# Sparse stages of layers 2 and 3: rows gathered by a list of source tokens per slot, and the third context's transforms moved to the end of layer 1's stage

## The edit

In layers 2 and 3 (GATHERED) the tokens are stored to DRAM in their order, and a new class Listing turns the slot numbers into a list, for each slot the token that belongs in it and the row where its result goes: bf16 one-hot matrices of place and block, 16 products into one bank, and small VectorE, ScalarE and GpSimd operations. GpSimd then gathers one block per indirect DMA from the stored tokens straight into xs. The first group of blocks is one block, the second is three, and all others are four as before. The shared expert of layer 3 copies its U bank out with ScalarE instead of reading it in VectorE's product. Layer 1 still scatters. In all three stages the weight of a token is applied when the two results are added to X, in sixteen operations, and no longer to a block's result. The transforms of the third context move from layer 2's stage to the end of layer 1's. The 14 warming products before the first turn stay in layer 1 alone.

```diff
-ROW = D + 2
+ROW = D + 1
 BLOCKS = {"L1f": 31, "L2f": 23, "L3f": 22}
+GATHERED = {"L1f": 0, "L2f": 23, "L3f": 22}
+COLLECTED = ()
+SCATTERED = [layer for layer in BLOCKS if GATHERED[layer] < BLOCKS[layer]]
+ROUND = 1.5 * 2.0 ** 23
...
+class Listing:
+    def __init__(self, nc, m, call, blocks, ps):
+        self.nc, self.m, self.n, self.ps = nc, m, blocks, ps
+        def sb(name, shape, dt=F32):
+            return m.ctx.enter_context(nc.sbuf_tensor(f"{name}_l{call}", shape, dt))
+        self.ahead, self.block_of, self.place_in = sb("ahead", [S, 16]), sb("block_of", [S, 16]), sb("place_in", [S, 16])
+        self.iotab = sb("iotab", [S, 128], BF16)
+        self.at_place = sb("at_place", [S, 16, 128], BF16)
+        self.in_block = sb("in_block", [S, 16, blocks], BF16)
+        self.scaled = sb("scaled", [S, 16, 3, blocks], BF16)
+        self.listed = sb("listed", [128, 3, blocks])
+        self.empty_row, self.row = sb("empty_row", [128, blocks]), sb("row", [128, blocks])
+        self.source, self.source_i = sb("source", [128, blocks]), sb("source_i", [128, blocks], I32)
+        self.result_i = sb("result_i", [128, blocks], I32)
+        (self.constants, self.blocks_known, self.lows_scaled, self.batches_scaled, self.places_known, self.inverted,
+         self.sources_ready, self.results_ready) = (
+            m.tally(f"listing_{x}") for x in ("constants", "blocks_known", "lows_scaled", "batches_scaled",
+                                              "places_known", "inverted", "sources_ready", "results_ready"))
...
+    def split(self, dve, slot, steps):
+        nc, m, n = self.nc, self.m, self.n
+        steps.done(dve, nc.vector.tensor_scalar(self.ahead[:], slot[:], -63.75, 1.0 / 128.0, ALU.add, ALU.mult))
+        steps.done(dve, nc.vector.tensor_scalar(self.ahead[:], self.ahead[:], ROUND, None, ALU.add))
+        steps.done(dve, nc.vector.tensor_scalar(self.block_of[:], self.ahead[:], -ROUND, None, ALU.add))
+        nc.vector.tensor_tensor(self.in_block[:], bcast_mid(m.w("iota128")[:, 0:n], 16), bcast_last(self.block_of[:], n),
+                                ALU.is_equal).then_inc(self.blocks_known.sem, self.blocks_known.by(1))
+        steps.done(dve, nc.vector.scalar_tensor_tensor(out=self.place_in[:], in0=self.block_of[:], scalar=-128.0,
+                                                       in1=slot[:], op0=ALU.mult, op1=ALU.add))
+        dve.wait_ge(self.constants.sem, self.constants.at(1))
+        for g in range(16):
+            t = nc.vector.tensor_scalar(self.at_place[:, g, :], self.iotab[:], self.place_in[:, g:g + 1], None,
+                                        ALU.is_equal)
+            if g % 4 == 3:
+                t.then_inc(self.places_known.sem, self.places_known.by(1))
+
+    def scale_lows(self, act):
+        nc, m = self.nc, self.m
+        act.wait_ge(self.blocks_known.sem, self.blocks_known.at(1))
+        nc.scalar.activation(self.scaled[:, :, 1, :], self.in_block[:], ACT.Copy, scale=m.w("numbers")[:, 0:1])
+        nc.scalar.activation(self.scaled[:, 0:8, 2, :], self.in_block[:, 0:8, :], ACT.Copy)
+        nc.scalar.activation(self.scaled[:, 8:16, 2, :], self.in_block[:, 8:16, :], ACT.Copy, scale=2.0
+                             ).then_inc(self.lows_scaled.sem, self.lows_scaled.by(1))
+
+    def scale_batches(self, pool):
+        pool.wait_ge(self.blocks_known.sem, self.blocks_known.at(1))
+        for k in range(2):
+            gs = slice(8 * k, 8 * k + 8)
+            t = self.nc.gpsimd.tensor_tensor(self.scaled[:, gs, 0, :], self.in_block[:, gs, :],
+                                             bcast_last(self.m.w("iota16")[:, 0:8], self.n), ALU.mult)
+        t.then_inc(self.batches_scaled.sem, self.batches_scaled.by(1))
+
+    def invert(self, pe):
+        pe.wait_ge(self.lows_scaled.sem, self.lows_scaled.at(1))
+        pe.wait_ge(self.batches_scaled.sem, self.batches_scaled.at(1))
+        for g in range(16):
+            if g % 4 == 0:
+                pe.wait_ge(self.places_known.sem, self.places_known.at(g // 4 + 1))
+            t = self.nc.tensor.matmul(self.ps, self.at_place[:, g, :], self.scaled[:, g, :, :].rearrange("p x j -> p (x j)"),
+                                      start=(g == 0), stop=(g == 15))
+        t.then_inc(self.inverted.sem, self.inverted.by(1))
+
+    def number_sources(self, dve, steps):
+        nc = self.nc
+        batch, low = self.listed[:, 0, :], self.listed[:, 1, :]
+        dve.wait_ge(self.inverted.sem, self.inverted.at(1))
+        steps.done(dve, nc.vector.tensor_copy(self.listed[:].rearrange("p x j -> p (x j)"), self.ps))
+        steps.done(dve, nc.vector.scalar_tensor_tensor(out=self.source[:], in0=batch, scalar=128.0, in1=low,
+                                                       op0=ALU.mult, op1=ALU.add))
+        nc.vector.tensor_copy(self.source_i[:], self.source[:]).then_inc(self.sources_ready.sem, self.sources_ready.by(1))
...
+    if DIRECT:
+        GROUPS = [range(0, 1), range(1, 4)] + GROUPS[1:]
+    group = {j: q for q, js in enumerate(GROUPS) for j in js}
+    last_of = {js[-1]: q for q, js in enumerate(GROUPS)}
+    next_group = {js[min(1, len(js) - 1)]: q + 1 for q, js in enumerate(GROUPS[:-1])}
...
+            if DIRECT:
+                sp.dma_start(m.dram["tokens"].rearrange("(b t) d -> t b d", t=S), source[:]
+                             ).then_inc(rows_stored.sem, rows_stored.by(16))
...
+            if DIRECT < NB:
+                sp.wait_ge(scattered.sem, scattered.at(16 * 12))
+                sp.wait_ge(last_scattered.sem, last_scattered.at(16 * 4))
+            for q in slots_loaded:
...
-            nc.gpsimd.tensor_copy(rows_out[:, :, :, D].bitcast(I32), m.w("numbers").rearrange("p (k b) -> p k b", k=2)
-                                  ).then_inc(numbered.sem, numbered.by(1))
-            pool.wait_ge(m.slots_set, 48)
-            pool.wait_ge(numbered.sem, numbered.at(1))
-            pool.wait_ge(copied_out.sem, copied_out.at(2))
-            pool.wait_ge(weight_set.sem, weight_set.at(1))
-            pool.wait_ge(placed.sem, placed.at(1))
-            for b in range(B):
-                for k in range(2):
-                    g = k * B + b
-                    done = scattered if b < 6 else last_scattered
-                    nc.gpsimd.indirect_dma_start(slots, bass.IndirectOffsetOnAxis(ap=slot_i[:, g:g + 1], axis=0),
-                                                 rows_out[:, k, b, :], None).then_inc(done.sem, done.by(16))
-            for j in range(NB):
-                pool.wait_ge(y_weighed.sem, y_weighed.at(j + 1))
-                number = xs[:, j, D:D + 1].bitcast(I32)
+            def gather(j):
+                done = gathered[j % GATHERS]
+                if j >= GATHERS:
+                    pool.wait_ge(done.sem, done.at(16 * (j // GATHERS)))
+                nc.gpsimd.indirect_dma_start(xs[:, j, 0:D], None, m.dram["tokens"],
+                                             bass.IndirectOffsetOnAxis(ap=listing.source_i[:, j:j + 1], axis=0)
+                                             ).then_inc(done.sem, done.by(16))
+
+            if DIRECT:
+                listing.set_constants(pool)
+                listing.scale_batches(pool)
+                pool.wait_ge(rows_stored.sem, rows_stored.at(16))
+                pool.wait_ge(listing.sources_ready.sem, listing.sources_ready.at(1))
+                for j in range(DIRECT):
+                    gather(j)
+            if DIRECT < NB:
+                nc.gpsimd.tensor_copy(rows_out[:, :, :, D].bitcast(I32),
+                                      m.w("numbers").rearrange("p (k b) -> p k b", k=2)
+                                      ).then_inc(numbered.sem, numbered.by(1))
+                pool.wait_ge(m.slots_set, 16 * len(SCATTERED))
+                pool.wait_ge(numbered.sem, numbered.at(1))
+                pool.wait_ge(copied_out.sem, copied_out.at(2))
+                pool.wait_ge(placed.sem, placed.at(1))
+                for b in range(B):
+                    for k in range(2):
+                        g = k * B + b
+                        done = scattered if b < 6 else last_scattered
+                        nc.gpsimd.indirect_dma_start(slots, bass.IndirectOffsetOnAxis(ap=slot_i[:, g:g + 1], axis=0),
+                                                     rows_out[:, k, b, :], None).then_inc(done.sem, done.by(16))
...
+            elif DIRECT:
+                pool.wait_ge(listing.results_ready.sem, listing.results_ready.at(1))
+            for j in range(0 if COLLECT else NB):
+                pool.wait_ge(y_copied.sem, y_copied.at(j + 1))
+                number = listing.result_i[:, j:j + 1] if j < DIRECT else xs[:, j, D:D + 1].bitcast(I32)
                 nc.gpsimd.indirect_dma_start(results, bass.IndirectOffsetOnAxis(ap=number, axis=0), xs[:, j, 0:D], None
                                              ).then_inc(returned.sem, returned.by(16))

         @block.tensor
         def _(pe):
             def turn(q):
```

(122 more changed lines are left out.)

153 lines of the change are left out of this document (96 added, 57 removed).

## What the kernel has to compute

```python
out = _swiglu(flat, shared_gate, shared_up, shared_down)
logits = flat @ router_w.T
probs = jax.nn.softmax(logits, axis=-1)
top_vals, top_idx = jax.lax.top_k(probs, TOP_K)
top_vals = top_vals / (top_vals.sum(-1, keepdims=True) + 1e-09)
combine = jnp.sum(jax.nn.one_hot(top_idx, E_ROUTED, dtype=flat.dtype) * top_vals[..., None], axis=1)
routed = jnp.zeros_like(flat)
for e in range(E_ROUTED):
    eo = _swiglu(flat, routed_gate[e], routed_up[e], routed_down[e])
    routed = routed + combine[:, e:e + 1] * eo
return (out + routed).reshape(orig_shape)
```

## Baseline

| | before |
|---|---|
| median of 3 runs | 1220.57 us (1219.39 to 1220.91) |
| profiled execution, its own time | 1218.35 us |
| its span | 1216.7 us |
| PE busy | 972.5 us (80%) |
| DVE busy | 844.3 us (69%) |
| ACT busy | 534.2 us (44%) |
| POOL busy | 565.4 us (46%) |
| scatters of rows to slots, GpSimd | layer 1 from 592.2 to 611.4, layer 2 from 853.8 to 872.9, layer 3 from 1110.2 to 1129.2 us (first and last start) |
| stores of results, GpSimd | 76 operations, 72.7 us busy, 957 ns median |
| DMA | 139.81 MB, 115 GB/s mean |
| granted TensorE clock, mean | 0.916 |

### One profiled run, no edit

How to read it: one execution, slowest core, us unless ns; L and a number is a source line. 1 busy time by engine, 2 the same in 40 slices (tenths; PEclk the granted TensorE clock), 3 DMA queues, 4 the chain that set the end, 5 groups by cost and what they waited for, 6 DMA issues and landing times. The chain is left out here.

```text
span 1216.7 us, 29907 instructions
## 1 busy us (share of the span) xinstructions
PE 972.5 (80%) x12222; PEld 699.0 (57%) x12232; DVE 844.3 (69%) x1508; ACT 534.2 (44%) x1334; POOL 565.4 (46%) x390
## 2 busy tenths in 40 slices
PE   6648778878889989998283898796796899857795
PEld 2237667667676555555273466454595566523795
DVE  6589999999996975587432796697223799754243
ACT  5634444444451843562142482284162788312121
POOL 3299999999985703111455310211543422003232
PEclk9859999999999999999597999999697999977898
DMA  3568889888968000000483000000672000005682
GB/s 121 132 189 223 217 229 233 229 234 227 227 179 307 2 1 1 1 2 1 120 238 117 1 2 1 1 2 1 225 252 93 1 2 2 1 1 185 219 303 73
DMA packets 74903, 139.81 MB, mean 115 GB/s; under 512 B 8544, under 2 KB 28912, under 8 KB 74544
## 3 DMA queue, kind: packets, MB, share of 16 engines
q1 hardware_dynamic: 70800, 129.72, 36.9%
q0 software_dynamic: 3968, 8.18, 1.9%
HBM read 128.04 MB, written 14.82 MB: 117 GB/s over the span
## 5 line engine op out<-in xcount | busy, mean ns | idle before, releaser
L936 ACT ACTIVATE shifted_a<-scores,nmax_a 128x128 f32<-128x128 f32 x768 | 207.8, 401 | 34.0 <-DVE nmax_a L870 28.9
L1588 ACT ACTIVATE decay<-decay 128x1016 f32<-128x1016 f32 x128 | 123.9, 1002 | 150.1 <-PE decay L1473 150.1
L373 POOL TENSOR_TENSOR rstd<-ve,neghalf 128x4 f32<-128x4 f32 x30 | 31.5, 1050 | 240.3 <-DVE ve L358 240.3
L1473 PE MATMUL decay<-delta,A_pairs 32*128 32x127 f32 x2048 | 82.6, 303 | 71.2 <-DVE small_pack L1632 33.6
L870 DVE TENSOR_REDUCE nmax_a<-scores 128x4 f32<-128x512 f32 x192 | 123.0, 684 | 16.5 <-PE scores L753 15.4
L877 DVE COPY PTs_a<-PT 128x512 f32<-128x512 f32 x192 | 124.3, 682 | 9.8 <-PE PT L766 9.5
L1473 PEld LDWEIGHTS decay<-delta,A_pairs 32*128 32x128 f32 x2048 | 69.8, 204 | 90.0 <-DVE small_pack L1632 39.5
L1930 POOL DMA_INDIRECT results<-xs_s x76 | 72.7, 956 | 104.3 <-DVE xs_s L2105 96.6
L766 PE MATMUL PT<-mamba_pack,shifted_a 128*128 128x128 f32 x768 | 117.6, 277 | 0.0
L766 PEld LDWEIGHTS PT<-mamba_pack,shifted_a 128*128 128x128 f32 x768 | 88.4, 141 | 22.7 <-issue 8.0
L1140 POOL TENSOR_TENSOR pos_bias<-pos_bias,B 128x1024 f32<-128x1024 f32 x37 | 88.3, 2408 | 5.9 <-DMA pos_bias<-du_rows 3.3
(11 more groups left out here) (485 smaller groups left out, 2251.4 us busy)
## 6 DMA issues: line engine op xcount, KB each, us to landing
pos_bias<-du_rows SPq DMA_DIRECT2D x74, 256.0 KB, 4.9
small_pack<-L3f_w SPq DMA_DIRECT2D x15, 768.0 KB, 4.9
O<-du_rows SPq DMA_DIRECT2D x38, 256.0 KB, 4.7
masked_cos<-du_rows SPq DMA_DIRECT2D x36, 256.0 KB, 4.8
masked_sin<-du_rows SPq DMA_DIRECT2D x36, 256.0 KB, 5.0
XN<-du_rows SPq DMA_DIRECT2D x36, 256.0 KB, 5.0
XNT<-du_rows SPq DMA_DIRECT2D x36, 256.0 KB, 4.9
small_pack<-L2f_w SPq DMA_DIRECT2D x15, 514.0 KB, 5.2
```

The source lines that it names most:

```text
L373: nc.gpsimd.tensor_tensor(rstd[:, bs], ve[:, bs], m.neghalf[:, bs], ALU.pow).then_inc(m.rstd_ready, 1)
L936: t = nc.scalar.activation(shifted[u % 4][:, j, :], scores[u % 5][:, j, :], ACT.Exp, scale=-1.0, bias=nmax[:, u % 5, j:j + 1])
L1473: t = nc.tensor.matmul(decay[(2 * p + side) % DEEP][:, s, i, 1:S], A_pairs[strip, c, 8 * q + 2 * i:8 * q + 2 * i + 2, :].rearrange("p j n ...
L1588: nc.scalar.activation(x, x, ACT.Exp, scale=-1.0).then_inc(decayed, 1)
```

## On the chip

Run time stayed within half a per cent, down by 0.48%.

The changed kernel takes 1214.58 us (median of 11 runs, 1211.35 to 1221.3), the kernel before 1219.14 us in the same sessions (median of 11, 1216.98 to 1224.6). The ratio is 0.9952 with a 95% interval of 0.9934 to 0.9970, that is 5.9 us less (3.7 to 8.0 us); the two medians as they stand are 4.6 us apart. The forecast was 1204 us, about three times that gain.

What follows compares the result with a forecast made beforehand. Scatters and read-back were taken to hold the first expert product in layers 2 and 3, with PE setting the pace afterwards. 1220.6 - 11 (layer 3) - 8 (layer 2) + 2 given back = about 1204 us, 1197 to 1212 in 8 of 10 cases.

Steps and rivals of the forecast that it cites:

- 2 us given back: Loss set against the gains: sixteen small VectorE weighing operations in each of three stages, and later weight fetches in layer 2.
- The sum's small operations cost 0.6 us a stage: Sum of results: sixteen small VectorE operations per stage replace four of 0.69 us, about 0.6 us in each of three stages.
- Nothing is lost between the stages: Stretches between the sparse stages: the forecast sum, 1220.6 - 11 - 8 + 2, has no term for a loss there.
- The transforms cost nothing in their new place: Context transforms leave a place the scatters hid for one that layer 1's returning results hide: zero cost.
- Layer 3 gains 11 us: Layer 3: first gather landed at 1125, first expert product at 1127 instead of 1138.4; about 11 us gained.
- Layer 2 gains 8 us, not 13: Layer 2: first product at about 867 instead of 880.2, but GpSimd's 46 x 1.26 = 58 us of issuing limits the gain.
- Weight fetches four us later: Layer 2: weight fetches start 4 us later, counted among what is given back.

## Afterwards

### Why the prediction was wrong

The kernel became faster, as forecast, by 5.9 us (3.7 to 8.0) and not by 16.6. The forecast was a gain of 11 us in layer 3 and 8 us in layer 2, less 2 us given back.

There are two causes of about the same size. The change pays back about 7 us outside the gathers, where the prediction had 2: with every layer scattering and the rest of the change kept, the kernel took 1229.44 us against 1221.26, 7.2 us more (4.0 to 10.3); with nothing but the weights moved from the blocks' results into the sum, 1226.84 against 1220.83, 6.7 us more (3.7 to 9.6). And the gathers give less than the 19 us that were forecast: 13 us by the times (7.2 + 5.9), 15.2 us by the two traces, with 6.9 us in layer 3 instead of 11. Step by step:

- *The sum's small operations cost 0.6 us a stage.* This term failed. A half of the sum was two additions over 512 elements, 0.69 us each; it is eight operations over 128 elements, 0.289 us each, together 2.31 us. The elements are the same, six more operations cost 0.94 us. The two halves follow one another between the landing of the results and the next stage, so it counts twice: from the first sum to the last variance operation of the norm it is 7.41 us in layers 1 and 2, with 5.62 and 5.61 before, and in the last stage 4.88 us from the first sum to the end of the last instead of 3.56, of which 1.1 us reach the end of the span. About 4.7 us in all. When the weights were left out and the two additions put back, it was 5.62 and 5.61 us again. The Trainium skill, "VectorE: DVE Perf Modes", the section on the errata of SBUF-source operations, has (N + 151)/0.96 ns for an fp32 addition over N elements; the trace agrees, with 0.69 us for 512 and 0.289 us for 128, the latter in an operation that also multiplies. The trace of the kernel before had the price too: an operation of this kind and size takes 0.29 us there, and sixteen of these less four at 0.69 us are 1.9 us a stage.
- *Nothing is lost between the stages.* The prediction's sum had no term for this, and that failed in the trace. In the trace after, layer 2's attention, context attention and last attention take 1.7, 1.5 and 0.7 us more with the same instructions; in the first two TensorE is seen at the low clock for a moment (granted clock 0.84 and 0.79 in the stretches from 672 to 683 and from 757 to 765 us, with 1.00 before). With the weights alone moved, the first of these came and the second did not; with the context transforms alone moved, the second came and the first not. So each of the two moves goes with a short low spell on products that stand on the path: moving the weights made a sum longer by 2 us, moving the transforms put 7 us of TensorE's work into a pause. What sets it off isn't settled, for the changed kernel with the cheap sums of before still shows the first. Nor do the times show a loss from the second: with the transforms alone moved the kernel took 1219.09 us against 1221.26 (5.6 us faster to 1.6 slower).
- *The transforms cost nothing in their new place.* In layer 1's stage itself this was right: 95.1 us with them and without. Layer 2's stage gained nothing by their leaving (99.2 us, with 98.3 when they stood in it).
- *Layer 3 gains 11 us, the first expert product starting as soon as the first gather has landed, 17.8 us after the slot numbers.* This failed by 4 us. The list was timed well: the source numbers were ready 8.7 us after the slot numbers, forecast 9.3. But TensorE still had the shared expert's down products to do, 64 matmul instructions, 7.3 us in the trace before and 9.05 us after, and VectorE's products ahead of them, for which TensorE idled 3.9 us; the first expert product came 22.0 us after the slot numbers. Before, all this was hidden behind the scatter, and TensorE really idled only 5.39 us in the end and 4.53 us in the middle. Measured, from slot numbers to last store: 6.9 us gained. When three quarters of the down products were left out, the first expert product came 4.3 us earlier, 17.7 us after the slot numbers and right behind the gather's landing, but the stage's last store only 1.1 us, for the clock was low for the first two blocks.
- *Layer 2 gains 8 us, not 13, because GpSimd has 46 operations to issue.* The size was right, 8.3 us from slot numbers to last store; the reason was not, so the size was met by luck. GpSimd did issue the 23 gathers and the first 18 stores back to back, one every 1.24 to 1.30 us, and was late with the stores from 893 to 914 us. But by 916 us it waited for results again, and the last stores followed TensorE's last products as before. The 5.5 us that the loop is longer lie on TensorE: block 1 came 3.9 us later behind block 0, for the landing of the second group's rows, and a later weight fetch held it 0.87 us; the remaining 0.7 us are not accounted for.
- *Weight fetches four us later.* They started 6.1 us after the slot numbers instead of 1.8, and it cost the one wait of 0.87 us.

The sum that was measured, on the two traces without their first 574 us, which the change does not touch: gathers 8.3 and 6.9 us; sums 4.7 us back; the stretches between the stages 4.6 us back; layer 3's slot numbers 0.9 us back, as TensorE waited 3.5 us for the shared expert's weights instead of 2.2, with the store of the tokens now issued beside them (that the store is the cause wasn't tried). That leaves about 5 us; the traces differ by 5.5.

### What to carry to other kernels

Before a wait is priced as a gain, list what the engine on the path does within it: in layer 3 the wait of 29 us for the first expert product, in which TensorE idled some 8 us and worked the rest, gave 6.9 us. Work that was moved off a loop, where it was hidden, into the sum at the stage's end was paid in full, and there the number of operations counts as much as the elements: price it with an operation of the same size from the trace. And a stage should be judged by marks at its ends in both traces, for stretches whose instructions did not change can be longer. A gain of the forecast size doesn't confirm its reason: look at which engine waited.

### What was unexpected of the hardware

The short spells of low clock repeat from kernel to kernel. Of the traces with the whole computation, the four with the weights applied in the sum show 70.7 us for layer 2's attention, to 0.02 us, and the two without show 69.0; the four with the transforms moved show 33.8 to 33.9 us for the context attention, and the two without 32.3. The two kernels that leave work out (the weights, and three quarters of the shared down products) have 70.7 and 70.5 us there, and 36.4 and 36.2 us for the context attention. So a spell's place seems to follow from what TensorE did before it, but what sets it isn't settled: the one without weights has the cheap sums of before and the slow attention all the same. The Trainium skill, "TensorE: Matmul & The Clock Gate", the section "What's actually happening", says that the gate is set by how busy TensorE has been recently; the traces agree in that the two levels, 2.05 and 1.06 us for the same eight matmuls (1.2 and 2.4 GHz), follow idle and busy stretches: in layer 3 before, the first products take 2.05 us behind 5.39 us of idle time.

Leaving out 48 of the shared expert's down products in layer 3 gave 4.3 us at the start of the loop and 1.1 us at its end: the first two blocks ran at the low clock instead (2.05 us for the first eight matmuls, 1.13 with all down products).

In layer 3 the first two gathers took GpSimd 1.50 and 1.35 us, the later ones 0.94 us, while VectorE was busy with the shared expert's products. Why was not tried.
